# Two graph layers on one core: the parts of b made with b, and five chunks' last block gathered by TensorE in one go

**Profile.** The page is one execution under the profiler, slowest core; times in us unless marked ns, Lnnn a source line. Parts: engine busy times, 40 slices in busy tenths (PEclk is TensorE's granted clock), DMA queues, the critical chain, the costliest instruction groups (busy, mean ns, idle before and its releaser), DMA issues. The chain is left out here.

```text
span 1354.2 us, 21794 instructions
## 1 busy us (share of the span) xinstructions
PE 986.3 (73%) x7164; PEld 774.4 (57%) x7164; DVE 815.7 (60%) x1157; ACT 229.4 (17%) x428; POOL 710.1 (52%) x773
## 2 busy tenths in 40 slices
PE   6587787778877786362488777788777686869855
PEld 6477686768777775251255444555555454546545
DVE  6467676767666664263476555557665665657732
ACT  3011101010101101122122112212221212222211
POOL 5655554555555554557255453554555455555560
PEclk7789988899888987586699898898888888989875
DMA  4953233323323222265265554555554555546521
GB/s 108 235 203 114 89 113 103 97 89 112 112 90 111 90 82 57 57 228 155 87 186 175 152 151 146 151 155 168 162 170 138 163 164 153 167 139 193 162 82 54
DMA packets 133549, 181.55 MB, mean 134 GB/s; under 512 B 55629, under 2 KB 66758, under 8 KB 133390
## 3 DMA queue, kind: packets, MB, share of 16 engines
q1 hardware_dynamic: 87598, 102.62, 24.4%
q0 software_dynamic: 23456, 37.63, 11.9%
q10 hardware_dynamic: 22464, 40.90, 8.2%
HBM read 104.05 MB, written 77.05 MB: 134 GB/s over the span
## 5 line engine op out<-in xcount | busy, mean ns | idle before, releaser
L609 POOL DMA_INDIRECT rows<-b_tab,pick x365 | 346.1, 948 | 318.5 <-DMA pick<-in_src 125.5
L551 POOL DMA_INDIRECT rows<-p_tab,pick x287 | 272.2, 949 | 223.4 <-issue 107.5
L1130 DVE TENSOR_TENSOR_SCAN fill<-same,fill,ps 128x512 f32<-128x512 f32 (+1 forms) x104 | 133.0, 1279 | 233.9 <-remote 181.1
L1314 PE MATMUL ps<-same 128*128 128x192 bf16 x2450 | 244.7, 267 | 12.2 <-issue 12.2
L1314 PEld LDWEIGHTS ps<-same 128*128 128x128 bf16 x2450 | 231.7, 107 | 25.5 <-issue 20.6
L1483 PE MATMUL ps<-place,p_out 128*128 128x384 bf16 x1275 | 236.6, 336 | 8.0 <-issue 7.5
L1483 PEld LDWEIGHTS ps<-place,p_out 128*128 128x128 bf16 x1275 | 123.7, 101 | 87.8 <-issue 22.4
L1465 PE MATMUL ps<-ident,scan 128*128 128x128 f32 x416 | 76.8, 312 | 133.1 <-DVE scan L1152 98.9
L876 DVE TENSOR_TENSOR same<-ps,agg_t 128x6400 bf16<-128x6400 f16 x49 | 170.5, 3479 | 2.2 <-remote 1.0
L983 DVE TENSOR_TENSOR_SCAN scan<-place,scan,ps 128x512 f32<-128x512 f32 (+1 forms) x52 | 66.6, 1280 | 147.6 <-PE ps L1350 144.4
L1465 PEld LDWEIGHTS ps<-ident,scan 128*128 128x128 f32 x416 | 63.4, 207 | 151.9 <-DVE scan L1152 104.2
(11 more groups left out here) (156 smaller groups left out, 993.1 us busy)
## 6 DMA issues: line engine op xcount, KB each, us to landing
seed_rows<-seeds SPq DMA_DIRECT2D x52, 512.0 KB
edges<-in_edge_t SPq DMA_DIRECT2D x104, 256.0 KB
seeds<-seed_rows SPq DMA_DIRECT2D x104, 256.0 KB
sum_rows<-back ACTq DMA_DIRECT2D x104, 256.0 KB
max_rows<-back ACTq DMA_DIRECT2D x52, 256.0 KB
rows<-b_tab,pick POOLq DMA_INDIRECT x365
same<-same_dram SPq DMA_DIRECT2D x6, 944.0 KB
rows<-p_tab,pick POOLq DMA_INDIRECT x287
```

What stands on the lines that cost most here:

```text
L551: nc.gpsimd.indirect_dma_start(out=rows[:, k, j, half * FE:(half + 1) * FE], out_offset=None, in_=p_tab[:, :], in_offset=bass.IndirectOffs ...
L609: nc.gpsimd.indirect_dma_start(out=rows[:, k, j, :], out_offset=None, in_=b_tab[:, :], in_offset=bass.IndirectOffsetOnAxis(ap=pick[:, k, j ...
L1130: nc.vector.tensor_tensor_scan(fill[:, k % 2, :], same2[:, bass.ds(CH * c, CH)], bank[k % 2], fill[:, (k + 1) % 2, CH - 1:CH], ALU.mult, A ...
L1314: last = nc.tensor.matmul(row_ps[:, half * NSPLIT * FE:(half + 1) * NSPLIT * FE], hot_src[:, k % 2, t, half, :], parts[:, t, :], start=(t ...
```

**Starting point.**

| what | before |
|---|---|
| median of 3 runs | 1359.85 us |
| the profiled execution | 1355.93 us, span 1354.2 us |
| TensorE matmul busy | 986.3 us, 73% |
| VectorE busy | 815.7 us, 60% |
| GpSimd busy | 710.1 us, 52% |
| ScalarE busy | 229.4 us, 17% |
| mean granted TensorE clock | 0.855 of full speed |

**Computes.**

```python
edge_index = jnp.stack([src, dst])
h = jnp.maximum(_layernorm(x), 0.0)
proj = h @ W_fs + b_fs
agg = jax.ops.segment_max(relu(proj[src]), dst, num_segments=3125)
x = x + h @ W_gn + b_gn + (agg @ W_gin + b_gin)
h = jnp.maximum(_layernorm(x), 0.0)
col, row = src, dst
msg_in = jnp.concatenate([h[row], h[col], edge_attr, u[0]], axis=1)
edge_messages = relu(msg_in @ W1.T + b1)
aggregated = jax.ops.segment_sum(edge_messages, row, num_segments=3125)
x = x + relu(jnp.concatenate([h, aggregated, u[0]], axis=1) @ W2.T + b2)
```

**Change tried.**

`b_parts` gets memory of its own. Room is made by laying small constants (`next_row`, `corner`, `u0_wide`, `iota_i`) into one half of what was `fill`, `msg` into `h`, and `agg1_t` and the scratch `b_rest` into `back`. The parts of b are made group by group between the stages, right behind b: ScalarE writes the first part beside its copy of b, VectorE subtracts, ScalarE rounds, VectorE subtracts again. Then, before the chunks of stage two, TensorE gathers the last block of chunks 0, 1, 3, 5 and 7 by one-hot products, two PSUM banks in turn, and VectorE sums the three parts into `rows`. GpSimd issues three gathers for each of the first eight chunks, 24 instead of 29. The indices of stage one's second four chunks go into the free upper slots of `pick`, and are loaded at once with the first four.

```diff
+FIRST = [0, 1, 3, 5, 7]
...
-        b_parts = place[:, 0:4 * NT * 2 * F].bitcast(bf16).rearrange("p (t c) -> p t c", t=NT)
+        b_parts = sb("b_parts", [P, NT, NSPLIT * F], bf16)
...
-            return (TPC - 1, int(k == 0)) if k % SHARE == 0 else (TPC, 0)
+            return (TPC - 1, 0) if k % SHARE == 0 else (TPC, -1)
...
-            for k in range(RING):
-                feed1(0, k)
+            for i in range(2):
+                for k in range(RING):
+                    feed1(i, k)
...
# ScalarE, for each group between the stages
-                nc.scalar.copy(ab[:, g.start:g.stop, F:2 * F],
-                               bank[6][:, 0:len(g) * F].rearrange("p (t f) -> p t f", f=F)).then_inc(b_ready, 1)
+                b_now = bank[6][:, 0:len(g) * F].rearrange("p (t f) -> p t f", f=F)
+                nc.scalar.copy(ab[:, g.start:g.stop, F:2 * F], b_now)
+                nc.scalar.copy(b_parts[:, g.start:g.stop, 0:F], b_now).then_inc(b_ready, 1)
...
+                if q > 0:
+                    copy_mid(q - 1)
...
-            act.wait_ge(b_ready, NG)
-            act.wait_ge(seeded, 16 * NT)
-            for q, g in enumerate(GROUPS):
-                nc.scalar.copy(b_parts[:, g.start:g.stop, 0:F], ab[:, g.start:g.stop, F:]).then_inc(b_hi_made, 1)
...
# VectorE, for each group between the stages
+                if q > 0:
+                    rest_of_b(q - 1)
+                if q > 1:
+                    low_of_b(q - 2)
...
# VectorE, before the chunks of stage two
+            def hots_first(m, n):
...
+                nc.vector.tensor_tensor(hot_src2[:, g.start:g.stop, :],
+                                        src_ps2.unsqueeze(1).to_broadcast([P, len(g), P]),
+                                        node_wide[:, g.start:g.stop, :], ALU.is_equal).then_inc(first_hot, 1)
...
+            def sum_first(m):
...
+                nc.vector.tensor_copy(to, part[:, 2 * F:]).then_inc(first_half, 1)
+                dve.wait_ge(first_half, 2 * m + 1)
+                nc.vector.tensor_tensor(to, part[:, F:2 * F], to, ALU.add).then_inc(first_half, 1)
+                dve.wait_ge(first_half, 2 * m + 2)
+                nc.vector.tensor_tensor(rows[:, FIRST[m], TPG, :], part[:, 0:F], to, ALU.add).then_inc(first_made, 1)
...
+            dve.wait_ge(b_parts_ready, NG)
+            for m in range(len(FIRST)):
+                stage_first(m)
+                for n in range(SHARE):
+                    hots_first(m, n)
+                if m > 0:
+                    sum_first(m - 1)
...
# TensorE, before the chunks of stage two
+            def piece_first(m, n):
...
+                for t in PIECES[n]:
+                    last = nc.tensor.matmul(first_ps[m % 2], hot_src2[:, t, :], b_parts[:, t, 0:NSPLIT * F],
+                                            start=(t == 0), stop=(t == NT - 1))
+                last.then_inc(first_piece, 1)
...
+            for m in range(len(FIRST)):
+                piece_first(m, 0)
+                if m + 1 < len(FIRST):
+                    spread_first(m + 1)
+                piece_first(m, 1)
...
+            pe.wait_ge(first_made, len(FIRST))
             for k in range(RING2):
                 work2(0, k)
```

More of the change, by code:

```diff
@@ L88, in gnn_program @@
         ident = sb("ident", [P, P])
-        next_row = sb("next_row", [P, P])
-        corner = sb("corner", [P, P])
+        once = sb("once", [P, CH])
+        next_row, corner, u0_wide = (once[:, n * P:(n + 1) * P] for n in range(3))
+        iota_i = once[:, 3 * P:].bitcast(i32)
         tile_i = sb("tile_i", [P, NT], i32)
-        iota_i = sb("iota_i", [P, P], i32)
         iota_bf = sb("iota_bf", [P, P], bf16)
@@ L203, in gnn_program @@
         zeros = seeds[:, 0:2, :, :].rearrange("p k r f -> p (k r f)")
-        fill = sb("fill", [P, 2, CH])
-        msg = sb("msg", [P, 2, CH])
+        fill = [sb("fill", [P, CH]), once]
+        msg = h[:, :, :, :].rearrange("p k t f -> p k (t f)")
         scan = sb("scan", [P, 2, CH])
         back = sb("back", [P, RING, CH])
+        b_rest = back[:, 0:2, :].rearrange("p k (t f) -> p k t f", t=TG)
+        agg1_t = back[0:FE + 2, 2:4, :].rearrange("p k (t f) -> p k t f", t=TG)
         ps = [ctx.enter_context(nc.psum_tensor(f"ps{i}", [P, 2 * CH], fp32)) for i in range(4)]
@@ L217, in gnn_program @@
         row_ps2 = bank[7][:, 0:NSPLIT * F]
+        first_ps = [bank[n][:, 0:NSPLIT * F] for n in (7, 4)]
         row_ps = bank[5][:, 0:2 * NSPLIT * FE]
@@ L276, in gnn_program @@
         row_split = sem("row_split")
-        b_hi_made = sem("b_hi_made")
+        first_staged = sem("first_staged")
+        first_spread = sem("first_spread")
+        first_hot = sem("first_hot")
+        first_piece = sem("first_piece")
+        first_half = sem("first_half")
+        first_made = sem("first_made")
         b_rest_made = sem("b_rest_made")
@@ L286, in gnn_program @@
         zeroed = sem("zeroed")
-        pick1_loaded = sems("pick1_loaded", RING)
-        got1 = sems("got1_", RING)
+        pick_loaded = sems("pick_loaded", RING2)
+        pick1_second = sem("pick1_second")
+        got = sems("got", RING2)
         turn = sem("turn")
@@ L305, in gnn_program @@
         carry_loaded = sem("carry_loaded")
+        ones_set = sem("ones_set")
         agg_got = sems("agg_got", NG)
@@ L347, in gathers1, with loaded1, got_in1 @@
             return (2 * TPG - 1) * n + int(k == 1) + whole
+        def loaded1(slot):
+            return 16 * LAST if slot < RING else 0
+        def got_in1(k):
+            return gathers1(k, NCH1 // RING) if k < RING else 0
         def gathers2(k):
-            return (TPC - 1, int(k == 0)) if k % SHARE == 0 else (TPC, 0)
+            return (TPC - 1, 0) if k % SHARE == 0 else (TPC, -1)
         @block.sync
@@ L381, in feed1 @@
                 g = RING * i + k
[L382 to L385, removed]
+                if not isinstance(i, int):
+                    sp.wait_ge(got[k], 16 * gathers1(k, i))
+                second = isinstance(i, int) and i == 1
+                sp.dma_start(pick[:, k + RING if second else k, 0:2 * TPG],
+                             src1[bass.ds(g, 1), :, :].rearrange("o p c -> (o p) c")
+                             ).then_inc(pick1_second if second else pick_loaded[k], 16)
             def zero1(i, k):
@@ L466, in pick2 @@
                     each, more = gathers2(k)
-                    sp.wait_ge(got2[k], 16 * (each * i + more))
+                    sp.wait_ge(got[k], 16 * (each * i + more + got_in1(k)))
                 elif k < RING:
-                    sp.wait_ge(got1[k], 16 * gathers1(k, NCH1 // RING))
+                    sp.wait_ge(got[k], 16 * gathers1(k, NCH1 // RING))
                 sp.dma_start(pick[:, k, 0:TPC], src2[bass.ds(c, 1), :, :].rearrange("o p c -> (o p) c")
-                             ).then_inc(pick2_loaded[k], 16)
+                             ).then_inc(pick_loaded[k], 16)
             def feed2(i, k):
@@ L542, in gather1 @@
                 g = RING * i + k
-                pool.wait_ge(pick1_loaded[k], 16 * i + 16)
+                slot = k
+                if isinstance(i, int) and i == 1:
+                    slot = k + RING
+                    pool.wait_ge(pick1_second, 16 * RING)
+                elif isinstance(i, int) and i == 0:
+                    pool.wait_ge(pick_loaded[k], 16)
+                else:
+                    pool.wait_ge(pick_loaded[k], 16 * i)
                 if not (isinstance(i, int) and i == 0):
@@ L552, in gather1 @@
                             out=rows[:, k, j, half * FE:(half + 1) * FE], out_offset=None, in_=p_tab[:, :],
-                            in_offset=bass.IndirectOffsetOnAxis(ap=pick[:, k, 2 * j + half:2 * j + half + 1], axis=0),
-                        ).then_inc(got1[k], 16)
+                            in_offset=bass.IndirectOffsetOnAxis(ap=pick[:, slot, 2 * j + half:2 * j + half + 1], axis=0),
+                        ).then_inc(got[k], 16)
                 if all_gathered1(i, k):
@@ L559, in gather1 @@
                             in_offset=bass.IndirectOffsetOnAxis(ap=src_i[:, g, half:half + 1], axis=0),
[L560 to L564, removed]
+                        ).then_inc(got[k], 16)
+            for i in range(2):
+                for k in range(RING):
+                    gather1(i, k)
+            with pool.Fori(2, LAST) as i:
                 for k in range(RING):
@@ L599, in gather2 @@
                 c = RING2 * i + k
-                pool.wait_ge(pick2_loaded[k], 16 * i + 16)
+                pool.wait_ge(pick_loaded[k], 16 * i + loaded1(k) + 16)
                 if not isinstance(i, int) or c >= RING2:
@@ L611, in gather2 @@
                         in_offset=bass.IndirectOffsetOnAxis(ap=pick[:, k, j:j + 1], axis=0),
-                    ).then_inc(got2[k], 16)
+                    ).then_inc(got[k], 16)
             for k in range(RING2):
@@ L713, in copy_agg1, with copy_mid @@
                                ).then_inc(agg1_t_ready, 1)
```

(105 more changed lines are left out.)

5 lines of the change are left out of this document (removed).

**Effect.** Run time went up by 1.4%.

The changed kernel took 1379.25 us (median of 10 runs, 1365.14 to 1388.21) against 1359.17 us (10 runs, 1341.65 to 1369.65) of the kernel before beside it: ratio 1.0136, 95% interval 1.0076 to 1.0196. It is slower by 1.4%, some 18.5 us.

A forecast was written before the change was run, and what follows sets the result against it. Between the edge loops no engine is full; GpSimd's unbroken scatters and gathers set the pace. Second chunk 6 us earlier plus 1 us in stage one: 1359.85 - 7 is 1353, 1352 with a small share for a vanishing stall; range 1336 to 1374.

The forecast's parts named there:

- the block would start near 614 and end near 641: Before stage two's chunks: 125 one-hot products (22 us), about 26 us with VectorE's work, done before GpSimd's gathers end near 650.
- The way to the other side: Start of stage two: VectorE's stall falls among the one-hot products, three or four 5 us rounds remain; kernel 1372 us.
- Five gathers fewer shorten the burst by 6 to 8 us: GpSimd's 29 gathers before stage two: five go, at 1.25 to 1.6 us each, so they end near 650.
- The 12.5 us of splitting leave the path at a cost of 2 us: Between the stages: splitting b moves into the pass before, adding 1.3 us per group to VectorE; 2 us lost there.
- The stall ends behind the burst: Start of stage two: VectorE and ScalarE's 23.9 and 24.5 us stop ends after GpSimd's gathers; second chunk near 654, not 660.
- One microsecond for the second indices: Stage one: GpSimd's 6.13 us wait for them goes, but it then waits for TensorE anyway, so 1 us gained.

**Why the prediction was wrong.**

The prediction was 1352 us (1336 to 1374), the measurement 1379.25 us, a ratio of 1.0136 where it expected 0.994.

**The step that failed: the block would start near 614 and end near 641, "still inside the burst".** It priced the block of one-hot products well: five times 25 products with VectorE's comparisons, about 26 us. With GpSimd silent until the block was done it took 25.2 us, and with plain loads by SyncE in place of the gathers 24.1. But it laid those 26 us beside GpSimd's burst of gathers as if they were free there, though the trace before showed VectorE and ScalarE standing still for 24 us in just that place. In the changed kernel the block took 51 us, 618.93 to 669.79, with VectorE idle for 9.28 and 14.53 us. Those 23.8 us are most of the 25.7 us by which the block was longer than with GpSimd silent, and the clock did most of the rest: the 125 products kept TensorE busy for 27.8 us, against 23.4 with GpSimd silent. TensorE was granted 0.68 of full speed from 615 to 670, and right after its idle times of 7.90 and 12.45 us half of it, 1.2 GHz (12 products in 4.02 us, where 12 at 2.4 GHz had taken 2.11 us). 16.3 us of the block were left when VectorE went on, 4.3 us behind the last gather. **That is the main cause: the block can't hide beside the gathers, so what it has left is added behind them.** Without the block, with its five gathers put back and everything else of the change kept, the kernel took 1360.92 us, ratio 0.9999 against 1.0136. With the gathers of the first eight chunks replaced by plain loads of the same size, the block kept, it took 1353.04 us, ratio 1.0001; that the same replacement helps the kernel before as much (ratio 0.9874) is taken up below.

**The way to the other side was named, and came.** "The stall now falls inside the block, chunks start near 672, 1372 us": they started at 669.79, and the time was 1379.25 us. It was given as the exception and was the case. The trace before had what was needed to see it: the stall began after VectorE's last comparison for the first chunk, the very kind of hand-over with TensorE of which the block consists.

**Five gathers fewer shorten the burst by 6 to 8 us: right, and worth nothing.** From the last scatter to the end of the last gather it was 31.1 us against 39.0. But the end of the burst no longer released the second chunk, only the rest of the block.

**The 12.5 us of splitting leave the path at a cost of 2 us: the price was off.** The splitting did go, but the pass in which b is made grew from 82.0 to 90.2 us, so that the block began at 618.93 and not near 614 although stage one had ended 7.1 us earlier. In all five traces of kernels that make the parts in the pass it took 90.2 to 93.9 us, in the three that do not 81.9 to 83.2. The prediction looked at VectorE's time (1.3 us a group) and not at the order on ScalarE. The timeline of the changed kernel there shows it:

```profile
598.95 0.69 DVE L1133 TENSOR_TENSOR back<-place,b_parts 128x512 f32<-128x512 f32 x1
599.55 0.68 DVE L1140 TENSOR_TENSOR b_parts<-back,b_parts 128x512 bf16<-128x512 f32 x1
599.67 0.62 ACT L743 CAST b_parts<-back 128x512 bf16<-128x512 f32 x1 [2.51 <-DVE back L1133]
...
600.19 0.59 ACT L671 ACTIVATE ht<-ps 128x512 f32<-128x512 f32 x1
...
600.84 2.08 PE L1319 MATMUL ps<-w,ht 128*128 128x128 f32 x8 [3.48 <-ACT ht L671]
```

ScalarE waits 2.51 us for VectorE's subtraction before it rounds the middle part, and the relu that TensorE needs for the next group stands behind that in ScalarE's program; TensorE then idles 3.48 us. From 565 to 619 ScalarE waited 11.0 us for the subtraction and TensorE 12.2 us for the relu, and GpSimd waited 27.1 us for rows to scatter, where it had been 19.3 us before (571 to 617). This reading is argued from the trace; no run isolated it.

**The stall ends behind the burst: right in kind.** In the six traces with a burst at full length the last stall ended 3.9 to 5.1 us behind the last gather. But the stall is not one piece: in the changed kernel and in the one without the block an earlier wait of 9.28 and 10.5 us ended while gathers were still being issued. What the prediction didn't see is that the stall was itself a cost that could be had: with plain loads the kernel before took 1340.74 us, ratio 0.9874. It also qualifies the main cause: the burst costs either kernel some 1.3%, and with it out of both the changed one is still behind by about as much, and of the 11.4 us by which its second chunk is then late the longer pass alone is 9.2. So the change has two prices, block and pass, that don't simply add: beside the burst the longer pass cost nothing measurable by itself (ratio 0.9999 with it and without the block) and the block is what counts. That the stall swallows the longer pass is inferred from this, not shown by a run of its own.

**One microsecond for the second indices: no more than that.** Alone, in the kernel before, they gave a ratio of 1.0034 (0.9983 to 1.0085). That stage one ended 7.1 us earlier in the changed kernel has another cause, which stays open.

**What to carry to other kernels.**

Before work is laid beside a long burst of gathers issued by GpSimd, look in the trace whether engines that wait for TensorE's results stand still there; if they do, work that passes back and forth between TensorE and another engine can cost most of its time again behind the burst (here 16.3 of some 25 us), and the shorter burst doesn't pay for it. When a wait is put down to an unknown cause, compare the recorded update of the semaphore with the end of the matmul that makes it. Here such waits run through the loops too: from 700 to 1300 us of the kernel before, one of VectorE's two scans per chunk waited 152.1 us in all, nearly always for a late update by TensorE; what it would give to take these away, no run tried. And an engine that works in program order is priced by what stands behind the new wait, not by the new instruction's own time.

**What the runs showed of the hardware.**

- While GpSimd issues indirect transfers back to back (one per 1.25 us), increments made by TensorE's matmuls become visible up to 25.9 us late, in small bunches; with GpSimd silent they come 0.01 to 0.02 us after the drawn end. Beside 24 or 29 plain loads of the same size, issued by SyncE within 11.45 and 13.88 us, none is over 0.02 us late. Beside the ordinary gathers of the loops they are up to 10.0 us late. Why is open: a signal held back and matmuls held back would look the same here.
- The drawn end of a matmul is no proof of its end. The Trainium skill, "Perfetto Trace Analysis", section "Tensor Engine Instruction (MATMUL, LD_WEIGHTS)", says that this end is computed from the instruction's size, and that the semaphore's update is pushed once PSUM has acknowledged all bytes. The traces agree in so far as update and drawn end differ, by 0.01 to 0.02 us with GpSimd silent and by 25.9 us at most; what held the acknowledgement or the update, no run here shows.
- The Trainium skill, "DMA: Bandwidth & Descriptors", section "SWDGE vs HWDGE vs iDMA", says that transfers issued from GpSimd and from SyncE enter different internal queues of the DMA engines, and that GpSimd writes the descriptors of its own into SBUF. That the two kinds differ fits the runs with plain loads (ratios 1.0001 against 1.0136, and 0.9874 against 1); which of their differences is the cause, no run here shows.
